# A second tile of each octet by single row fetches, from ScalarE's queue, in two passes of a graph network

**Trace summary.** The page is one execution under the profiler, slowest core; times in us unless marked ns, Lnnn a source line. Parts: engine busy times, 40 slices in busy tenths (PEclk is TensorE's granted clock), DMA queues, the critical chain, the costliest instruction groups (busy, mean ns, idle before and its releaser), DMA issues.

```text
span 10898.1 us, 169011 instructions
## 1 busy us (share of the span) xinstructions
PE 6063.0 (56%) x33212; PEld 5077.9 (47%) x33212; DVE 4546.7 (42%) x11039; ACT 2102.0 (19%) x5704; POOL 7772.3 (71%) x8227
## 2 busy tenths in 40 slices
PE   3555555535555555877777775344444455555556
PEld 2444444434444544666666664333333333333334
DVE  4444444413333333888888885122222222222222
ACT  1000000000000001666666663000000001111111
POOL 4777777677777775766666665777777767777775
PEclk8666666656666665888888886555655556656655
DMA  4111111122222221211111111111111111111111
GB/s 53 30 32 30 31 31 31 29 53 59 60 59 60 59 60 42 43 41 41 41 41 41 41 41 29 29 29 29 29 30 29 29 30 34 35 34 34 34 35 38
DMA packets 600927, 424.95 MB, mean 39 GB/s; under 512 B 425325, under 2 KB 468401, under 8 KB 600193
## 3 DMA queue, kind: packets, MB, share of 16 engines
q0 software_dynamic: 262912, 350.68, 15.2%
q1 hardware_dynamic: 324273, 64.68, 3.1%
q10 hardware_dynamic: 13008, 3.28, 0.2%
HBM read 386.43 MB, written 31.54 MB: 38 GB/s over the span
## 4 chain that ended last, share of the span: by engine, by line
POOL 51%; issue 24%; DVE 10%; PE 9%; ACT 3%; DVEq 1%; DMA 1%; POOLq 0%; SPq 0%; ACTq 0%
POOL ringS L861 26%; POOL srcI L861 12%; POOL dstI L861 12%; PE psA L1211 7%; ACT onehot L1148 2%; PE psD L1211 1%; DVE prod L1575 1%; PE psB L1211 1%; DVEq L2165 1%; DVE psB L1575 1%; DVE onehot L1575 1%; DVE work L1575 1%; DVE vecs L1575 1%; DVE vecA L1575 1%; DVE psB L1753 1%
## 5 line engine op out<-in xcount | busy, mean ns | idle before, releaser
L861 POOL DMA_INDIRECT ringS<-tab_h,ixS x3328 | 3143.1, 944 | 1254.6 <-issue 1033.1
L1575 DVE TENSOR_TENSOR acc<-acc,psA 64x128 f32 (+2 forms) x1040 | 293.8, 282 | 4136.2 <-PE psA L1211 4020.5
L1211 PE MATMUL psA<-onehot,msg 128*64 128x128 f32 x6656 | 1425.2, 404 | 1056.0 <-DVE onehot L1575 733.9
L1211 PE MATMUL psA<-onehot,ringS 128*65 128x128 f32 (+2 forms) x4992 | 1114.0, 415 | 1586.8 <-DVE onehot L1575 858.3
L861 POOL DMA_INDIRECT srcI<-tab_h,ixS x1664 | 1571.7, 945 | 507.4 <-issue 506.8
L1211 PEld LDWEIGHTS psA<-onehot,msg 128*64 128x64 f32 x6656 | 1285.3, 216 | 1312.6 <-issue 1310.7
L861 POOL DMA_INDIRECT dstI<-tab_h,ixS x1560 | 1473.4, 944 | 475.7 <-issue 475.4
L1211 PEld LDWEIGHTS psA<-onehot,ringS 128*65 128x65 f32 (+2 forms) x4992 | 1023.0, 257 | 1655.1 <-issue 1655.0
L1575 DVE TENSOR_TENSOR onehot<-psD,rel 128x1024 f32<-128x1024 f32 x832 | 1015.2, 1220 | 249.9 <-issue 249.9
L861 POOL DMA_INDIRECT ringS<-tab_sheaf,ixS x832 | 791.7, 952 | 459.0 <-issue 238.8
L1211 PE MATMUL psA<-onehot,srcI 128*65 128x128 f32 (+2 forms) x2496 | 559.2, 417 | 766.1 <-DVE onehot L1575 538.7
(11 more groups left out here) (253 smaller groups left out, 8252.3 us busy)
## 6 DMA issues: line engine op xcount, KB each, us to landing
side<-tab_h SPq DMA_DIRECT2D x9984, 0.2 KB
ringS<-tab_h,ixS POOLq DMA_INDIRECT x3328
side<-tab_h SPq DMA_DIRECT2D x3328, 0.5 KB
srcI<-tab_h,ixS POOLq DMA_INDIRECT x1664
dstI<-tab_h,ixS POOLq DMA_INDIRECT x1560
ringS<-tab_sheaf,ixS POOLq DMA_INDIRECT x832
attr<-in_edge_attr SPq DMA_DIRECT2D x207, 64.0 KB
srcI<-tab_sheaf,ixS POOLq DMA_INDIRECT x416
```

Source lines behind the costliest of these rows:

```text
L861: pool.indirect_dma_start(slot, None, table[:, :], bass.IndirectOffsetOnAxis(ap=index, axis=0))\
L1211: return nc.tensor.matmul(out_, lhsT, rhs, start=start, stop=stop)
L1575: return v.tensor_tensor(out_, a, b, op)
```

**Timings so far.**

| | before |
|---|---|
| time, median of 3 | 10,901.41 us |
| profiled execution, time and span | 10,899.94 us, 10,898.1 us |
| GpSimd busy | 7,772.3 us (71%) |
| TensorE matmul busy | 6,063.0 us (56%) |
| VectorE busy | 4,546.7 us (42%) |
| ScalarE busy | 2,102.0 us (19%) |
| chain that ended last: GpSimd, issue, VectorE, TensorE, ScalarE | 51%, 24%, 10%, 9%, 3% |
| DMA engines, mean over the span | 39 GB/s |

**Reference program.**

```python
h = relu(layernorm(x))           # SAGE: two convolutions, each: mean over the edges of h[src], by dst
x = x + L0(h, edge_index)
h = relu(layernorm(x))           # sheaf: 4x4 maps of both ends of an edge, applied to h[src], summed by dst
x = x + L1(h, edge_index)
h = relu(layernorm(x))           # linear: mean of [h[dst], h[src] - h[dst]] @ W over the edges
x = x + L2(h, src, dst)
h = relu(layernorm(x))           # GIN: sum over the edges of relu(h[src] + edge_attr @ We)
x = x + L3(h, edge_index, edge_attr)

def sage_conv(x, src, dst):      # the same shape of work in every pass: gather rows by src, add them up by dst
    agg = segment_sum(x[src], dst)
    return agg / max(deg, 1) @ W_l + b_l + x @ W_r
```

**Change tried.** In SAGE0 and LINEAR the last but one tile of an octet is no longer gathered by GpSimd. ScalarE reads its row numbers from a second table, `tab_above`, and fetches the 128 rows one by one into `above`, in batches of 32, 64 and 32 between its node work. In the first octet of SAGE0 all 64 tiles are gathered, so neither engine fetches rows there. Both tables of row numbers are laid out after the rows of relative destinations are stored, and their first entries in use are those of the second octet.

```diff
+ABOVE = (SAGE0, LINEAR)
...
-                last_of = tab_src[:, 0:NG * UT].rearrange("p (q t) -> p q t", t=OCT * UT)[:, :, OCT * UT - 1]
-                sp.dma_start(tab_side[0:NOCT, :].rearrange("q p -> p q"), last_of).then_inc(side_stored, 16)
-                sp.dma_start(tab_side[NOCT:NOCT + 1, :].rearrange("q p -> p q"), last_of[:, 0:1]).then_inc(side_stored, 16)
                 spread_rows()
-                sp.wait_ge(side_stored, 32)
+                for n, t in ((1, tab_side), (2, tab_above)):
+                    of = tab_src[:, 0:NG * UT].rearrange("p (q t) -> p q t", t=OCT * UT)[:, :, OCT * UT - n]
+                    sp.dma_start(t[0:NOCT, :].rearrange("q p -> p q"), of).then_inc(side_stored, 16)
+                    sp.dma_start(t[NOCT:NOCT + 1, :].rearrange("q p -> p q"), of[:, 0:1]).then_inc(side_stored, 16)
+                sp.wait_ge(side_stored, 64)
                 for k in range(2):
-                    side_indices(k, slice(0, 1))
+                    side_indices(k, slice(1, 2))
...
-                        for t in range(UT - (k in BESIDE and s == OCT - 1)):
+                        apart = 0 if s < OCT - 1 or (k == SAGE0 and e.first()) else (k in BESIDE) + (k in ABOVE)
+                        for t in range(UT - apart):
                             column = (s % 4) * UT + t
                             gather(tab, ring[e.r][:, t, 0:width], ixS[s // 4][:, column:column + 1], landed[e.r])
...
+                def fetch(k, e, first, last):
+                    table, width = {SAGE0: (tab_h0, C), SAGE1: (tab_h1, HID), LINEAR: (tab_h3, C)}[k]
+                    for p in range(first, last, 32):
+                        half_, at_ = divmod(p, P // 2)
+                        if p == 0:
+                            held(act, act_turns, (summed[1], Group(e.u, e.c + OCT - 1).pairs(NPAIR * k - 2)))
+                        if at_ == 0:
+                            held(act, act_turns, (above_index[half_], e.numbered(ABOVE, k)))
+                        _, rows_ = nc.values_load_multi_w_load_instructions(aboveI[:, p:p + 32], engines=[act.engine])
+                        for r, row in enumerate(rows_):
+                            act.dma_start(above[p + r:p + r + 1, 0:width], table[bass.ds(row, 1), 0:width])\
+                                .then_inc(above_in[k][half_], 16)
+                        if at_ + 32 == P // 2:
+                            above_indices(half_, bass.ds(e.octet(1, 1), 1))
...
-                def rows1(j):
+                def rows1(j, some):
                     stage(1, j, C + 1, C, octet_sums(SAGE0, j))
-                    keep_h1(j, B)
-
-                nodes(rows1)
+                    some(0, 32)
+                    relu_rows(1, j, B)
+                    some(32, 96)
+                    put(1, j, "hid_T", hT[:, chunk(j)], turnP, "hid_T_copied")
+                    some(96, 128)
...
-                def rows4(j):
+                def rows4(j, some):
                     stage(4, j, C, C, octet_sums(LINEAR, j))
-                    keep_h4(j)
+                    some(0, 32)
+                    std(4, j)
+                    some(32, 96)
+                    put(4, j, "ln_T", acc[0:C, chunk(j)], turnP[0:C, :], "ln_T_copied")
+                    some(96, 128)
...
-                    tile_sums(e.h, lhs, M, place, side if apart else None)
+                    others = {UT - 1: side} if apart else {}
+                    if apart and k in ABOVE:
+                        held(pe, pe_turns, *((above_in[k][half_], e.fetched(k)) for half_ in range(2)))
+                        others[UT - 2] = above
+                    tile_sums(e.h, lhs, M, place, others)
```

More of the change, by code:

```diff
@@ L107, in gnn_kernel @@
         tab_side = nc.dram_tensor("tab_side", (NOCT + 1, P), I32, kind="Internal").ap()
+        tab_above = nc.dram_tensor("tab_above", (NOCT + 1, P), I32, kind="Internal").ap()
         tab_src = nc.dram_tensor("tab_src", (P, (NG + 4) * UT), I32, kind="Internal").ap()
@@ L196, in gnn_kernel @@
         negp = sb("negp", [P, 1])
-        sideI = sb("sideI", [1, P], I32)
+        rowsI = sb("rowsI", [33, P], I32)
+        sideI, aboveI = rowsI[0:1, :], rowsI[32:33, :]
         side = sb("side", [P, HID])
+        above = sb("above", [P, C + 1])
         onesB = sb("onesB", [1, P], BF16)
@@ L305, in gnn_kernel @@
         attr_in = pair("attr_in")
+        above_index = pair("above_index")
+        above_in = {k: pair(f"above_in{k}") for k in ABOVE}
         side_stored, side_index = sem("side_stored"), pair("side_index")
@@ L393, in octets @@
         def octets(eng, visit, finish, enter=None):
-            with eng.Fori(0, LEAD) as u:
+            for s in range(OCT):
+                visit(Group(0, s), None)
+            with eng.Fori(0, LEAD - 1) as u:
                 for s in range(OCT):
-                    visit(Group(u, s), None)
+                    visit(Group(u, OCT + s), None)
             with eng.Fori(0, CI) as u:
@@ L450, in scaled, with first @@
                 return self.u * per + const
+            def first(self):
+                return isinstance(self.u, int) and self.u * OCT + self.c < OCT
             def index(self):
@@ L471, in landed_by, with fetched, numbered @@
             def landed_by(self, k, r, turns):
-                of = [16 * UT * 2 - 16 * (r == 3 and pass_ in BESIDE) for pass_ in range(k + 1)]
-                return self.octet(of[k], NOCT * sum(of[:k]) + (0, 16 * UT, of[k])[turns])
+                fewer = [16 * (r == 3) * ((pass_ in BESIDE) + (pass_ in ABOVE)) for pass_ in range(k + 1)]
+                of = [16 * UT * 2 - n for n in fewer]
+                whole = k == SAGE0 and self.first()
+                if whole:
+                    return (0, 16 * UT, 16 * UT * 2)[turns]
+                return self.octet(of[k], NOCT * sum(of[:k]) + fewer[0] + (0, 16 * UT, of[k])[turns])
+            def fetched(self, k):
+                return self.octet(16 * P // 2, 16 * P // 2 * (k != SAGE0))
+            def numbered(self, passes, k):
+                return self.octet(16, 16 * (1 + NOCT * passes.index(k) - 1))
             def landed(self, k):
@@ L752, in beside @@
                         if at_ == 0:
-                            held(sp, sp_turns, (side_index[half_], e.octet(16, 16 * (1 + NOCT * BESIDE.index(k)))))
+                            held(sp, sp_turns, (side_index[half_], e.numbered(BESIDE, k)))
                         n = min(32, last - p)
@@ L775, in octet @@
                                     refill(k, e)
-                                if k in BESIDE and not each:
+                                if k in BESIDE and not each and not (k == SAGE0 and e.first()):
                                     beside(k, e, 0, P // 2)
@@ L833, in sorted_ @@
                 for k in range(2):
-                    sp.wait_ge(side_index[k], 16 * (1 + NOCT * len(BESIDE)))
+                    sp.wait_ge(side_index[k], 16 * NOCT * len(BESIDE))
             by_windows(sp, spread, sorted_)
@@ L1111, in nodes, with above_indices @@
                         body(j)
-                def rows1(j):
-                    stage(1, j, C + 1, C, octet_sums(SAGE0, j))
-                    keep_h1(j, B)
-                nodes(rows1)
+                def above_indices(half_, row):
+                    part = slice(half_ * (P // 2), (half_ + 1) * (P // 2))
+                    act.dma_start(aboveI[:, part], tab_above[row, part]).then_inc(above_index[half_], 16)
+                def fetch(k, e, first, last):
[12 more added lines that the diff above has]
+                            above_indices(half_, bass.ds(e.octet(1, 1), 1))
@@ new lines, in fetching @@
+                def fetching(k, body):
+                    if k != SAGE0:
+                        fetch(k, Group(0, 0), 0, P)
+                    with act.Fori(0, LEAD - 1) as u:
+                        fetch(k, Group(u, OCT), 0, P)
+                    with act.Fori(0, CI) as j:
+                        body(j, lambda first, last: fetch(k, Group(j, OCT * LEAD), first, last))
+                    for j in range(CI, NCH):
+                        body(j, lambda first, last: None)
+                def rows1(j, some):
+                    stage(1, j, C + 1, C, octet_sums(SAGE0, j))
+                    some(0, 32)
[3 more added lines that the diff above has]
+                    some(96, 128)
@@ L1118, in sorted_ @@
+                act.wait_ge(side_stored, 64)
+                for k in range(2):
+                    above_indices(k, slice(1, 2))
+                for k in range(2):
+                    act.wait_ge(stored0[k], 16 * ((len(SPANS) + 1 - k) // 2))
+                fetching(SAGE0, rows1)
                 degrees()
@@ L1178, in sorted_ @@
                               lambda u, part: ac.enter(u, 3 * OCT), ac.leave)
-                def rows4(j):
+                def rows4(j, some):
                     stage(4, j, C, C, octet_sums(LINEAR, j))
-                    keep_h4(j)
-                nodes(rows4)
```

(18 more changed lines are left out.)

**After the run.** Change in run time: -0.3%.

The changed kernel took 10,865.79 us (median of 9 runs, 10,863.82 to 10,873.27) against 10,899.4 us of the kernel before beside it: a ratio of 0.997, 95% interval 0.9962 to 0.9978, so about 34 us faster, a little under half of the 71 us that were forecast, and above the range. The profiled execution has a span of 10,864.0 us.

The account below looks back on a forecast made before the run. The prediction took GpSimd's gathers to bound the first and fourth pass. From 10,901 us it took 62 us for 50 net gathers and 10 us at the start: about 10,830 us, range 10,814 to 10,852.

Parts of the forecast that it names:

- In the first and fourth pass GpSimd sets the pace.: First and fourth pass: GpSimd's gathers, 1.27 us each all told, set the pace; one gather less saves 1.25 us.
- 50 gathers less at 1.25 us, about 62 us.: 26 octets of the fourth pass and 25 of the first lose one gather each, one returns: about 62 us saved.
- About 10 us at the start.: Start: layout moved behind the stores of window rows lets ScalarE clear the sums and VectorE begin sooner, 10 us saved.
- The single row fetches are on time.: ScalarE's 128 rows take 58 us, with staging and node work about 65 us of an octet of about 79 us.
- The feared 0.6 us a row: Two queues slow each other; ScalarE, about 85 us an octet, sets the pace: near 11,105 us; chance of slower 0.09.

**Why the prediction was wrong.**

The change made the kernel 34 us faster, 10,865.8 instead of 10,899.4 us, where about 71 us were forecast. The main cause: in the first pass the gathers taken from GpSimd uncovered a second limit that had nearly the same pace. VectorE and TensorE take turns on each group there (compare, sum, add, next group), 78.53 us an octet, and GpSimd's 63 gathers took 78.6 us. With 62 gathers GpSimd was through 22.9 us earlier, but the sums ended 4.1 us earlier. With the histogram of sources, which the two engines make in this pass alone, taken over half of the tiles (so that the degree counts are short), the first pass of the changed kernel became 25.3 us shorter and the kernel took 10,844.7 us; the same cut in the kernel before the change left it at 10,897.3 us.

- **"In the first and fourth pass GpSimd sets the pace."** Right for the fourth, wrong for the first; this is the step that failed. It was read from GpSimd alone: 1.27 us a gather (the stand of 36.32 us at the pass's end included) and hardly any waits for others. An engine without waits may be a limit; it need not be the only one. So the step from there, that a gather taken from GpSimd comes off the path as long as its row fetches are on time, did not hold: they were on time, and the pass still became only 5.0 us shorter. In the kernel before, TensorE waited for VectorE's one-hot in 184 groups between 300 and 2,130 us and for gathered rows twice; in the fourth pass it waited for rows in 144 and for the one-hot in 44 (6,800 to 8,650 us).
- **50 gathers less at 1.25 us, about 62 us.** The 26 of the fourth pass were 32 us forecast and 31.2 us measured. The 24 net of the first pass were 30 us forecast; start and pass together gave 5.0 us. With these gathers put back on GpSimd in the first pass, and the row fetches and all else left, that pass grew by 7.7 us, 5.8 of them in two octets in which TensorE's node work ran at a granted clock of 0.50.
- **About 10 us at the start.** Wrong, and in two steps. The clearing of the sums came 12.9 us earlier, more than estimated, but VectorE's start did not follow it: it came 16 us after the clearing's end, 1.0 us earlier than before the change. With the layout of the row numbers moved behind the first sums it came 4.0 us after, as in the kernel before. So the moved and doubled layout had shifted its cost from ScalarE's path to VectorE's. And even with VectorE 10.5 us earlier only 5.4 us were left at the end of the first pass, the third pass was 7.4 us longer, and the kernel took 10,864.0 us.
- **The single row fetches are on time.** Right. ScalarE paid 0.40 us a row (the forecast took 0.453), an octet's fetches and node work from staging to the last row took 2,064.2 - 2,001.7 = 62.5 us (forecast 65), and the two queues did not slow each other: SyncE's 64 rows took 28.7 us in mid-pass, before the change and after. The feared 0.6 us a row did not come.
- **Not foreseen:** the third pass, whose work no part of the change touches, took 3.8 us longer in the profiled execution.

The Trainium skill, in "Perfetto Trace Analysis", section "Identifying the Most-Contended Engine", advises improving the engine with the highest occupancy first. In the first pass of the kernel before (180 to 2,192 us) that is GpSimd, busy for 1,493.29 us of 2,012, against 1,037.05 of TensorE's products, 949.98 of its weight loads and 879.64 of VectorE. The trace does not bear the advice out there: the limit behind it was a loop of two engines, each busy for about half of the time.

Why VectorE starts late while a layout lands is shown only as far as the move goes. The two layouts consist of single 4-byte elements, 13.0 KB that took 18.1 and 20.2 us to land, and between 125 and 135 us the DMA share reads 1.11, against 0.14 before the change. The Trainium skill, in "DMA: Bandwidth & Descriptors", section "Rules for kernel authors", says that a DMA whose last dimension isn't contiguous turns into one descriptor per element; the trace agrees, with 10,472 packets under 512 B between 85 and 150 us against 6,914 before the change, 3,558 more, where the second table has 27 x 128 = 3,456 elements. VectorE enters a new branch of the program at that point. In "Runtime: NRT & Kernel Launch", section "Instruction fetch mechanics", the Trainium skill says that a taken branch out of the fetched window has to bring its target page in by a DMA first. That would make a full set of DMA engines hold up VectorE. The traces hold something that fits: between 120 us and VectorE's start, packets of 8 KB on the instruction queue took at most 0.6 us in the three profiled executions without a layout at that point, and up to 2.6, 2.9 and 3.8 us in the three with it. But the queue does not name the engine that it feeds, and no run here separates this from other reasons, so the mechanism is not shown.

**What to carry to other kernels.**

Before work is taken from the engine without gaps, look at who waits at the place where the paths meet: if the consumer waits for another engine and not for the data, a second limit is close behind, and its period should be measured in the same stretch. Ask this pass by pass; the same edit was worth 31 us in one pass and 5 in another, which also makes a histogram. And a slow transfer that is moved off one path lands beside the next one: follow it to where it now overlaps.

**What had not been expected of the hardware.**

SyncE and ScalarE fetched single rows at the same time without slowing each other: 0.45 us and 0.40 us a row, and GpSimd's gathers beside them stayed at 0.94 us. The same products of TensorE's node work took 0.49 us a pair at the upper clock and 0.79 us at the lower, and with all of that work at a granted clock of 0.50 an octet of the first pass, with the full histogram, took 81.2 to 81.5 us instead of 78.5: differences of a few us between two kernels can come from where the clock falls.

The length of the third pass differed, in one profiled execution of each kernel: 2,378.9 and 2,378.8 us in the two without ScalarE's fetches, 2,382.7, 2,387.7, 2,389.6 and 2,390.1 us in the four with them, though no operation of the pass itself is changed. The granted clock over the pass goes with it, 0.80 in the three shorter ones and 0.79 in the three longer; whether it is the cause was not tested.
